# A graph network's first layer by a table of products per node instead of outer products per edge

**Profiler page.** One profiled execution on the slowest core, in us unless ns is written; L12 is line 12 of the kernel. 1 busy time (PEld: TensorE's weight loads), 2 busy tenths in 40 slices (PEclk: granted clock), 3 DMA queues, 4 the chain that ended last, 5 costly groups with the idle time before them and its releaser, 6 DMA issues. The chain is left out here.

```text
span 2065.4 us, 45175 instructions
## 1 busy us (share of the span) xinstructions
PE 1874.1 (91%) x12850; PEld 1397.8 (68%) x12851; DVE 1688.8 (82%) x1936; ACT 1296.9 (63%) x1885; POOL 768.8 (37%) x517
## 2 busy tenths in 40 slices
PE   0899999999998999999999995999999999999774
PEld 0455555555555999999999994666666666666674
DVE  4799999999998999999999984777777777677695
ACT  1444444444445999999999982666666666666662
POOL 0334444433331000000000004888888888888100
PEclk9999999999998999999999996999999999999655
DMA  5333333333331000000000003444444443444000
GB/s 157 112 108 112 112 112 110 112 112 107 111 109 31 1 0 0 0 0 0 0 0 0 0 0 73 95 93 94 95 95 95 94 94 91 95 95 95 3 0 9
DMA packets 116964, 135.34 MB, mean 66 GB/s; under 512 B 43663, under 2 KB 101527, under 8 KB 116934
## 3 DMA queue, kind: packets, MB, share of 16 engines
q1 hardware_dynamic: 96400, 123.40, 21.7%
q0 software_dynamic: 19200, 10.07, 3.5%
q10 hardware_dynamic: 1334, 1.51, 0.2%
HBM read 115.82 MB, written 18.63 MB: 65 GB/s over the span
## 5 line engine op out<-in xcount | busy, mean ns | idle before, releaser
L883 PE MATMUL src_sums_ps<-src_place,src_masked 125*128 125x400 f32 x3200 | 582.6, 344 | 5.7 <-DVE src_place L844 5.7
L883 PEld LDWEIGHTS src_sums_ps<-src_place,src_masked 125*128 125x128 f32 x3200 | 582.2, 189 | 6.5 <-DVE src_masked L837 6.4
L1150 DVE TENSOR_SCALAR pick_m<-index_m,node_id 128x1000 fp32r<-128x1000 int16 x550 | 424.9, 824 | 186.5 <-PE gather_ps_m L1283 174.5
L1129 POOL DMA_INDIRECT node_rows_m<-hidden_table,src_id_m x400 | 527.0, 1317 | 121.8 <-issue 116.3
L501 DVE TENSOR_TENSOR outer_m<-bond_ps_m,x_sb_m 128x1000 f32<-128x1000 f32 x400 | 470.3, 1197 | 55.6 <-PE turned_ps_m L600 46.2
L1283 PE MATMUL gather_ps_m<-pick_m,pair_parts 128*128 128x500 f32 x1300 | 392.2, 418 | 9.6 <-DVE pick_m L1150 9.6
L687 POOL TENSOR_TENSOR bond_m<-bond_whole_m,bond_m 64x1000 fp32r<-64x1000 f32 x100 | 233.2, 2332 | 350.1 <-ACT bond_m L548 350.1
L805 ACT ACTIVATE src_place<-node_iota,src_quarter_col 125x800 fp32r<-125x800 int16 x300 | 287.8, 960 | 54.3 <-PE src_sums_ps L883 54.1
L844 DVE TENSOR_SCALAR src_place<-node_iota,src_quarter_col 125x800 fp32r<-125x800 int16 x500 | 298.9, 631 | 10.6 <-PE src_sums_ps L883 3.3
L1283 PEld LDWEIGHTS gather_ps_m<-pick_m,pair_parts 128*128 128x128 f32 x1300 | 225.5, 192 | 97.1 <-issue 42.0
L644 PE MATMUL bond_ps_m<-bond_m,spread_bond_sb 128*128 128x500 f32 x800 | 274.4, 425 | 2.6 <-POOL bond_m L687 2.4
(11 more groups left out here) (136 smaller groups left out, 1714.9 us busy)
## 6 DMA issues: line engine op xcount, KB each, us to landing
index_m<-row_table SPq DMA_DIRECT2D x150, 250.0 KB, 3.3
gathered_m<-window_table SPq DMA_DIRECT2D x200, 64.0 KB, 1.8
bond_whole_m<-bond_rows SPq DMA_DIRECT2D x200, 62.5 KB, 2.4
bond_parts_dram<-bond_m SPq DMA_DIRECT2D x100, 125.0 KB, 3.0
bond_m<-bond_parts_dram SPq DMA_DIRECT2D x100, 125.0 KB
bond_m<-bond_parts_dram SPq DMA_DIRECT2D x200, 62.5 KB
mask_m<-half_table SPq DMA_DIRECT2D x100, 125.0 KB, 2.8
node_rows_m<-hidden_table,src_id_m POOLq DMA_INDIRECT x400
```

What stands on the lines that cost most here:

```text
L883: last = nc.tensor.matmul(sums_ps[:, a, b, 0:HALF_QUARTER], masked[:, slot, t, 2 * a:2 * a + 2, :].rearrange("p q c -> p (q c)"), place[:, ...
L1129: pool.indirect_dma_start(node_rows[:, slot, t, :], None, hidden_table, bass.IndirectOffsetOnAxis(src_id[:, at:at + 1], 0)).then_inc(rows_ ...
L1150: nc.vector.tensor_scalar(pick[:, pick_slot(h), :], index[:, slot, :], node_id[:, h:h + 1], None, ALU.is_equal).then_inc(pick_ready, 1)
```

**Timings so far.**

| | us |
|---|---|
| median of 3 runs | 2068.19 (2066.51 to 2069.87) |
| the profiled execution's own time | 2067.22 |
| its span in the trace | 2065.4 |

**Task.**

```python
# N = 3125 nodes, 100000 edges sorted by dst, 32 features per node, 16 per edge
def _L0_gnn_ref(atom_features, bond_features, pair_indices, kernel, bias):
    edge_mats = (bond_features @ kernel + bias).reshape(e, d, d)
    neighbors = atom_features[pair_indices[:, 1]]          # x[dst]
    transformed = jnp.einsum('eij,ej->ei', edge_mats, neighbors)
    return jax.ops.segment_sum(transformed, pair_indices[:, 0], num_segments=n_atoms)

edge_index_t = jnp.stack([src, dst], axis=1)
x = _layernorm(x + _L0_gnn_ref(x, edge_attr_16, edge_index_t, L0_kernel, L0_bias))
x = _layernorm(x + _L1_gnn_ref(x, edge_attr_16, ..., src, dst))   # a second layer
```

**Modification.** For every node a table of 17 rows of 32 values is made ahead of the loop: row b is the layer's kernel of bond value b times x[node], row 16 the bias times x[node] (3200 x 17 x 32 float32 in DRAM, 7 MB). In the loop 250 edges (a piece) share a window of 384 table rows (22 nodes), loaded as three chunks of 128 rows. TensorE spreads the 17 bond values of each edge over the window's rows, VectorE keeps those of the edge's own node (compare and multiply in one instruction), and TensorE multiplies by the table's rows. Bond rows are split in tiles packed over 128 partitions: the first 8 rounds in the preparation, the rest in chunks of 4 rounds during the loop, with loads and stores issued by ScalarE; SyncE loads the parts, a group of 500 edges on partitions 0 to 32 and the next on 64 to 96. Loads have four slots. The general case, of edges whose dst lie further apart, becomes a branch of its own. The core of the diff:

```diff
+PIECE = 2 * EDGE_TILE
+CLOSE_CHUNKS = 3
+CLOSE_ROWS = CLOSE_CHUNKS * 128
 # preparation
+            def _(pe):
+                for h in range(NODE_TILES):
...
+                        last = nc.tensor.matmul(edge_ps[:, h % EDGE_PS, part, 0:ROW * D // 2], x_cols_sb[rows, h * NODE_TILE:(h + 1) * NODE_TILE],
+                                                node_kernel_sb[rows, here], start=True, stop=True)
...
+                for h in range(NODE_TILES):
+                    act.wait_ge(edge_made, h + 1)
+                    nc.scalar.activation(edge_rows[:, h, :].rearrange("p (a r) -> p a r", a=2), edge_ps[:, h % EDGE_PS, :, 0:ROW * D // 2],
+                                         ACT.Copy).then_inc(edge_copied, 1)
...
+                        act.dma_start(edge_table.rearrange("(h p r) d -> p h (r d)", p=NODE_TILE, r=ROW)[:, tiles, :], edge_rows[:, tiles, :]).then_inc(edge_stored, 16)
...
-                sp.dma_start(window_table.rearrange("(h p) c -> p h c", p=NODE_TILE),
-                             x_wide[:, :, :, :, :].rearrange("p h s r d -> p h (s r d)").bitcast(F32)).then_inc(wide_stored, 16)
 # message stage, SyncE
-                    lowest = [sp.value_load(first[0:1, 1, bass.ds(s * SUPER_GROUPS + k, 1)], min_val=0, max_val=TABLE_TILES * NODE_TILE - WINDOW_NODES)
-                              for k in range(SUPER_GROUPS)]
...
+        def load_rows(engine, s, slot, pieces):
+
+            first_rows = [engine.value_load(piece_first[0:1, bass.ds(s * PIECES + w, 1)], min_val=0, max_val=(N - 1) * ROW) for w in pieces]
+            for w, row in zip(pieces, first_rows):
+                engine.dma_start(table_rows[:, slot, w, :, :], edge_table[bass.ds(row, CLOSE_ROWS), :].rearrange("(p c) d -> p c d", c=CLOSE_CHUNKS)
+                                 ).then_inc(table_loaded[slot], 16)
+
+        def sync_close(sp):
+            def body(s, slot):
...
+                for k, at in enumerate((start, second)):
+                    sp.dma_start(bonds[k * HALF_ROWS:k * HALF_ROWS + SPLIT * BOND, slot, :].bitcast(F32), bond_parts_dram[:, bass.ds(at, GROUP)]
+                                 ).then_inc(bond_loaded[slot], 16)
+                if not early(s, TABLE_SLOTS):
+                    sp.wait_ge(product_done, s * CLOSE_CHUNKS - (TABLE_SLOTS - 1) * CLOSE_CHUNKS)
+                    sp.sem_inc(slot_free, 1)
+                sp.dma_start(near[:, slot, :], row_table[ROWS_DST_NEAR:ROWS_DST_NEAR + 1, bass.ds(start, SUPER)].partition_broadcast(128)).then_inc(index_loaded[slot], 16)
+                if not early(s, TABLE_SLOTS):
+                    sp.wait_ge(turned_done, s * CLOSE_CHUNKS - (TABLE_SLOTS - 1) * CLOSE_CHUNKS)
+                    sp.sem_inc(slot_free, 1)
+                load_rows(sp, s, slot, range(PIECES))
 # VectorE
-                    nc.vector.tensor_tensor(outer[:, k, 2 * j:2 * j + 2, :], bond_ps[:, 2 * j:2 * j + 2, 0:GROUP],
-                                            x_sb[:, k:k + 1, :].to_broadcast([128, 2, GROUP]), ALU.mult).then_inc(outer_done, 1)
+                for c in range(CLOSE_CHUNKS):
+                    dve.wait_ge(spread_done, s * CLOSE_CHUNKS + c + 1)
+                    by_group = lambda a: a.rearrange("p (k e) -> p k e", e=GROUP)
+                    nc.vector.scalar_tensor_tensor(out=by_group(product[:, slot % 2, c, :]), in0=by_group(near[:, slot, :]), scalar=close_node[:, c:c + 1],
+                                                   in1=spread_ps[:, SUPER_GROUPS * c:SUPER_GROUPS * (c + 1), 0:GROUP],
+                                                   op0=ALU.is_equal, op1=ALU.mult).then_inc(product_done, 1)
 # ScalarE
+                elif slot == 1:
+                    act.wait_ge(chunk_loaded, count * 16 + 16)
+                    wait(act, chunk_stored, count * 32)
+                    nc.scalar.activation(chunk_high[:, :], chunk_whole[:, :], ACT.Copy).then_inc(high_done, 1)
+                elif slot == 2:
+                    act.wait_ge(low_done, count + 1)
+                    for part, of in ((bond_parts_dram[0:BOND, :], chunk_high), (bond_parts_dram[BOND:, :], chunk_low)):
+                        act.dma_start(by_segment(part[:, bass.ds(start, CHUNK)]), of[:, :].bitcast(F32)).then_inc(chunk_stored, 16)
 # TensorE
+            def spread(s, slot, c):
+
+                for k in range(SUPER_GROUPS):
+                    rows = slice(k * HALF_ROWS, k * HALF_ROWS + BOND_ROWS)
+                    last = nc.tensor.matmul(spread_ps[:, SUPER_GROUPS * c + k, 0:GROUP], spread_close_sb[rows, c, :], bonds[rows, slot, :],
+                                            start=True, stop=True)
+                last.then_inc(spread_done, 1)
+
+            def turn(s, slot, c):
+                to = turn_bank(slot)[:, 0:SUPER_GROUPS * EDGE_TILE]
+                for w in range(PIECES):
+                    last = nc.tensor.matmul(to[w * D:(w + 1) * D, :], table_rows[:, slot, w, c, :], product[:, slot % 2, c, w * PIECE:(w + 1) * PIECE],
+                                            start=c == 0, stop=c == CLOSE_CHUNKS - 1, skip_group_check=True)
+                last.then_inc(turned_done, 1)
```

More of the change, by code:

```diff
@@ new lines, in _ @@
+                sp.dma_start(by_prep(row_table[ROWS_DST, :]), pick_16[:, 0, :]).then_inc(rows_stored, 16)
+                sp.dma_start(by_prep(row_table[ROWS_DST_NEAR, :]), near_16[:, :]).then_inc(rows_stored, 16)
+                sp.dma_start(by_prep(row_table[ROWS_SRC, :]), pick_16[:, 1, :]).then_inc(rows_stored, 16)
+                sp.wait_ge(halves_ready, 2)
+                for side in range(2):
+                    for half in range(HALVES):
+                        sp.dma_start(by_prep(half_table[side, half, :]), halves[:, side, half, :]).then_inc(rows_stored, 16)
@@ L244, in _ @@
             @block.scalar
             def _(act):
[L246 to L271, removed]
@@ L318, in _ @@
                                             op0=ALU.mult, op1=ALU.add))
[L319 to L321 removed]
+                for p in range(PREP_PIECES):
+                    at = slice(p * PIECE, (p + 1) * PIECE)
+                    step(v.tensor_scalar(near_16[:, at], rows_f[:, 0, at], piece_low[:, p:p + 1], None, ALU.subtract))
                 v.sem_inc(rows_ready, 1)
@@ L483, in vector_part @@
-        def vector_part(dve, near):
+                wait(sp, pick_ready, s * len(VECTOR_PICKS) - len(VECTOR_PICKS))
+                sp.sem_inc(slot_free, 1)
+                wait(sp, first_ready, s - 1)
+                sp.sem_inc(slot_free, 1)
+                sp.dma_start(index[:, slot, :], row_table[ROWS_DST:ROWS_DST + 1, bass.ds(start, SUPER)].partition_broadcast(128)).then_inc(index_loaded[slot], 16)
+                if first_use(s):
+                    sp.wait_ge(bond_cleared, 1)
+                elif not (isinstance(s, int) and s < 2):
+                    store_bonds(sp, s, slot, before)
@@ new lines, in message_stage, with store_bonds, load_bonds, store_last_bonds @@
+    def message_stage():
+        ctx = ExitStack()
+        name = lambda n: f"{n}_m0"
+        turned = sb(ctx, name("turned"), [128, 2, SUPER_GROUPS, EDGE_TILE], F32)
+        turned_ps = pb(ctx, name("turned_ps"), [128, BANK])
+        send_ps = pb(ctx, name("send_ps"), [128, BANK])
+        spread_ps = pb(ctx, name("spread_ps"), [128, SUPER_GROUPS + CHUNKS, BANK])
+        TABLE_SLOTS = 4
+        index_loaded = [sem(name(f"index_loaded{i}")) for i in range(TABLE_SLOTS)]
+        bond_loaded = [sem(name(f"bond_loaded{i}")) for i in range(TABLE_SLOTS)]
+        bond_stored = [sem(name(f"bond_stored{i}")) for i in range(2)]
+        bond_cleared = sem(name("bond_cleared"))
+        bond_high = sem(name("bond_high"))
+        bond_split = sem(name("bond_split"))
+        slot_free = sem(name("slot_free"))
+        turned_done = sem(name("turned_done"))
+        turned_copied = sem(name("turned_copied"))
+        send_done = sem(name("send_done"))
+        send_copied = sem(name("send_copied"))
+        SUPER_TILES = SUPER_GROUPS * GROUP_TILES
+        def store_bonds(sp, s, slot, start):
+            sp.wait_ge(bond_split, s - 1)
+            sp.sem_inc(slot_free, 1)
+            at = BONDS_AT[0]
+            sp.dma_start(bond_parts_dram[:, bass.ds(start, SUPER)], bond[at:at + SPLIT * BOND, slot, :].bitcast(F32)).then_inc(bond_stored[slot], 16)
+        def load_bonds(sp, slot, start):
+            for at in BONDS_AT[:SPLIT]:
+                sp.dma_start(bond_whole[at:at + BOND, slot, :], bond_rows[:, bass.ds(start, SUPER)]).then_inc(bond_loaded[slot], 16)
+        def store_last_bonds(sp):
+            for slot in range(2):
+                store_bonds(sp, SUPERS + slot, slot, (SUPERS - 2 + slot) * SUPER)
+            for slot in range(2):
+                sp.wait_ge(bond_stored[slot], 16 * (SUPERS // 2))
+        def bond_low(slot):
+            low = bond[64:128, slot, :]
+            nc.gpsimd.tensor_tensor(low, bond_whole[64:128, slot, :], low, ALU.subtract).then_inc(bond_split, 1)
+        far_ctx = ExitStack()
```

(149 more changed lines are left out.)

335 lines of the change are left out of this document (162 added, 173 removed).

**Forecast.** The prediction took SyncE's queue to bound the first layer's loop, at 5.35 instead of 5.71 us per round: 2068 - 36 (100 rounds) + 10 (preparation) = 2042 us, 8 in 10 between 1930 and 2120.

**After the run.** The edit cost 6.3% of the run time.

The changed kernel takes 2199.08 us (median of 4 runs, 2197.34 to 2199.64) against 2068.57 us (the kernel before with a fourth run added to the three above): a ratio of 1.063 (95% interval 1.0612 to 1.0649), slower by 130.5 us.

A forecast was written before the change was run, and what follows sets the result against it.

The forecast's parts named there:

- VectorE's work falls to about 3.6 us per round: First layer's loop: three fused multiply-and-compare instructions replace outer products and pick, 3.59 us instead of 5.52 us per 1,000 edges.
- SyncE's queue takes VectorE's place as the limit: First layer's loop: SyncE, working 4.85 us per 1,000 edges before, sets the new period with seven transfers and four values.
- I take the low end, 5.35 us, as values read back to back should share their latency.: SyncE's loop period: two more values at 0.1 to 0.55 us each, taken low, giving -36 us over 100 rounds.
- the stated span: SyncE's period per 1,000 edges in the new loop, forecast at 5.4 to 6.3 us.
- Four slots hide latency but add no issue rate.: Loads in the loop: the four slots cover latency but do not let SyncE issue faster; no separate size given.
- TensorE's work shrinks.: First layer's loop: six spreads instead of eight, twelve turns instead of twenty, no gather; no time given.
- The preparation costs 10 us more.: Ahead of the loop: 3.5 MB more at 237 GB/s are 15 us, partly under other work, so 10 us added.
- The strongest way to the other side: each register load at its full price, 2127 us.: Loop case: each register load costs 0.55 us, SyncE needs 6.2 us per round, kernel 2127 us; slower overall given 0.34.

**Why the prediction was wrong.**

Forecast were 2042 us, 26 us faster, with 1930 to 2120 us; measured were 2199.08 us, 130.5 us slower. The direction was wrong and the time lies outside the range.

The main cause of the outcome is SyncE. In the changed loop it issues seven transfers per 1,000 edges and reads four values from memory into registers, without one wait, and needs 6.95 us per round; the old round took 5.80 us (207 outer products, four to a round, in 300 us; the forecast's 5.71 us counted 35 waits in 200 us). The loop grew by 99.5 us, less than 100 times the difference, as twelve of the rounds are written out ahead of the loop and behind it, where most take 5.8 us. The preparation grew by 34.0 us. With the values not read at all, transfers unchanged, the kernel took 2096.64 us; with half of the window loads and of the values moved to ScalarE 2096.03 us. Either takes off about 103 us, all of the loop's growth.

Point by point:

- *VectorE's work falls to about 3.6 us per round.* Right: three instructions of 1.254 us (priced at 1.197), 3.76 us. It was worth nothing, since VectorE no longer set the pace.
- *SyncE's queue takes VectorE's place as the limit.* Right, and the ground for it was sound: SyncE worked 4.85 us of an old round (4.9 us with the round at 5.80 us).
- *"I take the low end, 5.35 us, as values read back to back should share their latency."* This is the step that failed: the price of two more values, put at 0.1 to 0.55 us each and taken at the low end. They share nothing; four in a row cost as much apiece as two did in the old loop: each value takes about 0.65 us, its load 0.267 us and its bounds check another 0.17 us, and one load per pass of four rounds takes 1.0 to 1.4 us. With 0.65 us per value the forecast's own sum is 4.85 + 0.44 + 1.30 - 0.1 = 6.49 us, and the slow load adds some 0.2 us. Of the measured 6.95 us some 0.25 us are left, which no run traced to an instruction; the stated span ended at 6.3 us. The rounds written out ahead of the loop and behind it read the same four values at 0.62 us each, and most take 5.8 us, inside that span; it is in the loop, with the slow load and with longer gaps between the same issues, that a round grows to 6.95 us. The old loop had these instructions too: its trace shows the same loads (0.267 us) and checks (0.152 and 0.018 us), so the term could have been read instead of guessed. Only the slow load is new. With the checks alone left out the kernel took 2125.96 us, 73 us less.
- *Four slots hide latency but add no issue rate.* Right: VectorE still waited 77.8 of 200 us for the load of node numbers that it compares with, which had been issued late.
- *TensorE's work shrinks.* Right in matmuls, wrong in time, and this was not seen at all. In the changed loop the same turn (a matmul of a product with the table's rows) takes 0.624 us instead of 0.373 us, the time that it also took where a granted clock of 0.50 (1.2 GHz) was recorded. While SyncE needed 6.95 us without a wait, this made no difference to the measured time, but it is why relieving SyncE gave 2096 us and not the 1935 to 1965 us then expected: TensorE needs 5.83 us per round at that rate, as long as the old round. With window loads on two queues and two useless matmuls added before each turn, the clock read 1.00 (2.4 GHz), a round fell to 5.04 us and the kernel to about 2024 us in three runs of four; in the fourth, at a mean clock of 0.776, it took 2415.10 us.
- *The preparation costs 10 us more.* Mis-sized: 34.0 us. Up to the loop's first load the kernel before moved 50.7 us x 160 GB/s = 8.1 MB, the changed one 84.7 us x 179 GB/s = 15.2 MB, 7.1 MB more and not 3.5: the table's inputs are loaded four times and the first bond parts pass through DRAM here. Issuing the constants before SyncE's waits left 2198.22 us, issuing the indices ahead of the table's inputs gave 2204.88 us. That the bytes are the cause is argued from this; no run took bytes away. The rows hold a rival that no run tested: SyncE's own work. The change moves transfers of the preparation from ScalarE (13 before the old loop, 5 now) to SyncE (30, now 63), and from 43.48 to 79.81 us SyncE issues 39 of them without a pause, while the DMA engines are far from full, with a share of 0.32 from 50 to 70 us and of 0.39 from 60 to 80 us.
- *The strongest way to the other side: each register load at its full price, 2127 us.* It came to pass, with 0.65 instead of 0.55 us per value, the slow load on top, and three times the extra preparation. The stated range ended at 2120 us, below the price that the forecast itself had put on this case.

**What to carry to other kernels.**

An engine that only issues loads has a period of its own. Add up its issues, its waits and above all its register instructions, which a timeline may leave out and the view of the source line shows, before work is moved to dynamically addressed loads; here each value read cost 0.65 us, more than the 0.33 us in which the transfer that it addressed was issued. When several engines are near the same period, work out the next limit at the rate that its instructions would run at, not the rate that they had in the old loop.

**What the runs showed of the hardware.**

- TensorE stayed at a granted clock of 0.50 (1.2 GHz) while a matmul was in flight for 200 of 200 us (spreads of 33 rows, turns of 32 columns). After a burst of 16 full-size matmuls ahead of the loop it ran at full rate (eight turns in 0.63 us), and some 5 us into the loop it fell to 0.50 (eight turns in 1.06 us). With two full-size matmuls added to each chunk it read 1.00 (2.4 GHz) from 300 to 500 us in the run that was traced; one run of four took 2415.10 us at a mean clock of 0.776, so they do not hold it every time. The Trainium skill, "TensorE: Matmul & The Clock Gate", section "What's actually happening", says that the lower rate is the default and that activity releases it. The burst agrees. Why matmuls in flight without a gap did not keep the rate up, no run here shows.
- The granted clock can read 1.00 where matmuls take as long as at 0.50: the changed kernel's windows say 1.00 at 300 to 500 us beside turns of 0.624 us, and the same turns stand beside 0.50 once a burst had made the clock change. That the column begins at 1.00 until a first change is recorded is a reading of these two traces. Durations of one shape are the safer sign.
- A small load can hold the issuing engine for long when the DMA engines are loaded. With the constants issued early, at a DMA share of 0.86 over the first 45 us, it was 14.06 us for the tail of x (6.6 KB) and 13.26 us for the identity (64 KB), against 0.35 to 1.5 us for the eleven single loads between the two.
